# Placing one-hots of a routed decoder layer: choice by choice and contiguous, instead of broadcast with choices innermost

**Profile.** One profiled execution on the slowest core, in us unless ns is written; L12 is line 12 of the kernel. 1 busy time (PEld: TensorE's weight loads), 2 busy tenths in 40 slices (PEclk: granted clock), 3 DMA queues, 4 the chain that ended last, 5 costly groups with the idle time before them and its releaser, 6 DMA issues.

```text
span 856.0 us, 14689 instructions
## 1 busy us (share of the span) xinstructions
PE 832.1 (97%) x4466; PEld 706.5 (83%) x4466; DVE 551.0 (64%) x849; ACT 390.2 (46%) x620; POOL 505.5 (59%) x516
## 2 busy tenths in 40 slices
PE   8999999999999999999999999999999999999995
PEld 7888898888877888888887788888888888888884
DVE  6776767685657788998769775544555544555431
ACT  5333433343133533443652255555655555655552
POOL 2187777786248678864621434666656666656654
PEclk9999999999999999999999999999999999999998
DMA  8634343434118897760210496888999889999866
GB/s 285 215 102 138 107 143 118 148 108 151 47 37 293 282 307 243 238 202 8 98 52 8 139 340 154 212 219 190 190 199 221 200 217 189 193 201 220 208 115 85
DMA packets 69993, 145.90 MB, mean 170 GB/s; under 512 B 11712, under 2 KB 23488, under 8 KB 69824
## 3 DMA queue, kind: packets, MB, share of 16 engines
q1 hardware_dynamic: 52928, 104.90, 37.9%
q0 software_dynamic: 17024, 40.48, 26.1%
HBM read 100.37 MB, written 44.99 MB: 170 GB/s over the span
## 4 chain that ended last, share of the span: by engine, by line
PE 68%; DMA 9%; DVE 8%; issue 6%; POOL 5%; ACT 1%; SPq 1%; POOLq 0%; DVEq 0%; ACTq 0%
PE PS L226 17%; PE PS L228 17%; PE PS L227 16%; PE PS L239 9%; DMA stat_d<-mean_var 4%; PE PS L1796 4%; DMA Tz<-stat_d 3%; POOL prod L392 2%; DVE QY L1189 2%; DMA prod_hl_d<-prod 2%; POOL QY L392 1%; POOL xn L409 1%; PE PS L744 1%; DVE term L1179 1%; PE PS L749 1%
## 5 line engine op out<-in xcount | busy, mean ns | idle before, releaser
L226 PE MATMUL PS<-QY_rounded,wh 128*128 128x512 f32 (+1 forms) x376 | 153.2, 408 | 0.0
L228 PE MATMUL PS<-QY_rounded,wl 128*128 128x512 f32 (+1 forms) x376 | 145.7, 388 | 0.0
L1511 POOL DMA_INDIRECT out_y<-QY,idy x72 | 114.4, 1589 | 44.7 <-ACT QY L1605 33.8
L227 PE MATMUL PS<-QY_rounded,wh 128*128 128x512 f32 (+1 forms) x312 | 120.1, 385 | 0.0
L2067 DVE TENSOR_TENSOR hTl<-hh,hTh 128x512 fp32r<-128x512 f32 (+1 forms) x39 | 27.5, 704 | 107.5 <-ACT hTh L1586 107.5
L1488 POOL DMA_INDIRECT xg<-xs_d,idx x64 | 77.1, 1204 | 28.8 <-issue 14.2
L228 PEld LDWEIGHTS PS<-QY_rounded,wl 128*128 128x128 f32 x376 | 70.6, 188 | 15.1
L226 PEld LDWEIGHTS PS<-QY_rounded,wh 128*128 128x128 f32 x376 | 71.1, 189 | 11.0
L1082 POOL TENSOR_TENSOR term<-Y,Q 128x768 f32<-128x768 f32 x32 | 59.7, 1866 | 31.6 <-PE PS L239 10.6
L1605 ACT ACTIVATE QY<-PS,WPOS 128x512 f32<-128x512 f32 x76 | 52.3, 688 | 55.3 <-PE PS L228 55.3
L2049 DVE TENSOR_TENSOR wl<-ws,wh 128x1024 fp32r<-128x1024 f32 x57 | 69.9, 1225 | 9.5 <-ACT wh L1594 9.4
(11 more groups left out here) (256 smaller groups left out, 2120.3 us busy)
## 6 DMA issues: line engine op xcount, KB each, us to landing
ws<-in_gu_w SPq DMA_DIRECT2D x38, 512.0 KB, 5.5
prod_hl_d<-QY SPq DMA_DIRECT2D x18, 576.0 KB, 3.6
ws<-in_dn_w SPq DMA_DIRECT2D x20, 512.0 KB, 6.8
C<-in_ctx SPq DMA_DIRECT2D x32, 256.0 KB, 5.4
odd_high<-prod_hl_d SPq DMA_DIRECT2D x12, 576.0 KB, 5.7
odd_low<-prod_hl_d SPq DMA_DIRECT2D x12, 576.0 KB, 5.8
Tz<-kpad_d SPq DMA_DIRECT2D x20, 256.0 KB, 5.3
xs_d<-xn SPq DMA_DIRECT2D x16, 256.0 KB, 2.0
```

Source lines behind the costliest of these rows:

```text
L226: pe.matmul(out_, lh, rh, start=first, stop=False)
L227: pe.matmul(out_, lh, rl, start=False, stop=False)
L228: return pe.matmul(out_, ll, rh, start=False, stop=last)
L1511: nc.gpsimd.indirect_dma_start(out=out, out_offset=bass.IndirectOffsetOnAxis(ap=idy[:, t:t + 1], axis=0), in_=yo[:, t], in_offset=None, co ...
```

**Old kernel.**

| what | value |
|---|---|
| median of three runs | 857.2 us |
| span of the profiled execution | 856.0 us |
| TensorE (PE) busy | 832.1 us, 97% |
| DVE busy | 551.0 us, 64% |
| ACT busy | 390.2 us, 46% |
| POOL busy | 505.5 us, 59% |
| chain that ended last | PE 68%, DMA 9%, DVE 8%, issue 6%, POOL 5% |
| between 463 and 483 us: busy | PE 19.02, DVE 16.84, ACT 1.85, POOL 2.54 us of 20 |
| granted TensorE clock between 463 and 483 us | 1.00 |

**Reference program.**

```python
logits = x @ gate_weight.T
scores = jax.nn.sigmoid(logits)
...
_, sel = jax.lax.top_k(masked, TOP_K)          # 4 of 16 experts for each token
w = jnp.take_along_axis(scores, sel, axis=1)
...
def body(acc, inp):
    g, u, d, we = inp
    y = jax.nn.silu(x @ g.T) * (x @ u.T) @ d.T
    return (acc + we[:, None] * y, None)
...
out = _moe(x, w, sel, gate_proj, up_proj, down_proj)
shared = jax.nn.silu(x @ shared_gate.T) * (x @ shared_up.T) @ shared_down.T
return (out + shared).reshape(B, S, H)
```

**Change tried.** The one-hots of the four choices lie one after the other, each contiguous, in the same buffers. For each tile and choice, one `tensor_scalar` compares a new row of 128 numbers (`iota_c`) with that choice's low part, and another compares it with the column and multiplies by the token's number. The scalars are read per partition from LOW, HIF and tok; LOW and HIF are now f32. The separate column one-hot, its buffer and its semaphore go. ScalarE makes `iota_c` in one more operation ahead of the routing.

```diff
-        LOW, HIF = (sb(n, [P, NT, TOPK], F16) for n in ("LOW", "HIF"))
+        LOW, HIF = (sb(n, [P, NT, TOPK]) for n in ("LOW", "HIF"))
+        iota_c = sb("iota_c", [P, P], F16)
...
-        lowhot = [Tzh[k // 2][:, k % 2] for k in range(HOT)]
-        colhot = [C2h[k // 2][:, k % 2] for k in range(HOT)]
-        colval = [prodh[:, k] for k in range(HOT)]
+        lowhot = [Tzh[k // 2][:, k % 2].rearrange("p n r -> p (n r)").rearrange("p (r n) -> p r n", r=TOPK) for k in range(HOT)]
+        colval = [prodh[:, k].rearrange("p n r -> p (n r)").rearrange("p (r n) -> p r n", r=TOPK) for k in range(HOT)]
...
+                act.activation(iota_c[:], free[:], ACT.Copy).then_inc(iota_done, 1)
...
-                        mm = pe.matmul(PS[:, 5, 0:NCOL], lowhot[p][:, :, r], colval[p][:, :, r],
+                        mm = pe.matmul(PS[:, 5, 0:NCOL], lowhot[p][:, r], colval[p][:, r],
...
-                def columns(t):
+                def rows(t):
                     p = t % HOT
                     if t >= HOT:
                         wait_apart(dve, hot_used, t - HOT + 1)
-                    dve.tensor_tensor(colhot[p][:], iota_r[:, 0:NCOL], HIF[:, t].unsqueeze(1).broadcast_to([P, NCOL, TOPK]),
-                                      ALU.is_equal).then_inc(col_hot, 1)
-
-                def rows(t):
-                    p = t % HOT
-                    dve.tensor_tensor(lowhot[p][:], iota_r[:], LOW[:, t].unsqueeze(1).broadcast_to([P, P, TOPK]),
-                                      ALU.is_equal).then_inc(low_hot, 1)
+                    for r in range(TOPK):
+                        one = dve.tensor_scalar(lowhot[p][:, r], iota_c[:], LOW[:, t, r:r + 1], None, ALU.is_equal)
+                    one.then_inc(low_hot, 1)
 
                 def values(t):
                     p = t % HOT
-                    wait_apart(dve, col_hot, t + 1)
-                    dve.tensor_scalar(colval[p][:].rearrange("p n r -> p (n r)"), colhot[p][:].rearrange("p n r -> p (n r)"),
-                                      tok[:, t:t + 1], None, ALU.mult).then_inc(val_hot, 1)
+                    for r in range(TOPK):
+                        one = dve.tensor_scalar(colval[p][:, r], iota_c[:, 0:NCOL], HIF[:, t, r:r + 1], tok[:, t:t + 1],
+                                                ALU.is_equal, ALU.mult)
+                    one.then_inc(val_hot, 1)
 
                 def one_hots(t):
-                    columns(t)
                     rows(t)
                     values(t)
 
+                dve.wait_ge(iota_done, 2)
                 for t in range(HOT):
                     one_hots(t)
```

More of the change, by code:

```diff
@@ L1351, in decoder_program @@
         sel_done, we_done, count_ps = sem("sel_done"), sem("we_done"), sem("count_ps")
-        low_hot, col_hot, hot_used, idx_ready = sem("low_hot"), sem("col_hot"), sem("hot_used"), sem("idx_ready")
+        low_hot, hot_used, idx_ready = sem("low_hot"), sem("hot_used"), sem("idx_ready")
         w_in5 = [sem("gate_up0_in"), sem("gate_up1_in"), sem("down_in")]
```

**Effect.** Change in run time: +1.2%.

The changed kernel takes 865.16 us (median of six runs, 862.88 to 869.56) against 856.41 us before (median of six). The ratio is 1.0123, with a 95% interval of 1.0102 to 1.0144: slower by 8.7 to 12.3 us. The profiled execution has a span of 867.8 us against 856.0 us; it is the slowest of the six, so the trace shows 11.8 us of difference.

A forecast was written before the change was run, and what follows sets the result against it. TensorE was taken to set the end. DVE's one-hots add 0.6 us per tile, about 9.6 us over sixteen tiles; the 3.0 us of slack absorb part, leaving about 7 us on the path: 864 us, range 857 to 869.

The forecast's parts named there:

- The price of the new operations: DVE's one-hots: 4 x 0.16 + 4 x 0.21 = 1.5 us per tile, 0.6 us more than before.
- TensorE waits, and shorter matmuls gain nothing: Placing matmuls: TensorE waits for DVE at nearly every tile, about 7 us on the path; shorter matmuls gain nothing.
- The 3.0 us of slack absorb part: DVE's 3.02 us wait for the placing matmuls absorbs part of about 9.6 us, leaving about 7 us.
- The rival: DVE's one-hots: free scalar operands give 0.88 us per tile, matmuls up to 3 us back, about 854 us; faster: 0.14.

**Why the prediction was right in its time and wrong in one step.**

The main cause of the measured slowdown (865.16 us against 856.41, ratio 1.0123) is that each of the eight short operations reads one or two scalars per partition from memory, and that costs more than the shorter stream saves. With constants in place of these scalars (which leaves the routed contribution out), and the same operations, shapes and matmuls, the kernel took 854.95 us against 855.5 before, ratio 0.9982 (0.9957 to 1.0006): nothing of the slowdown is left.

- **The price of the new operations: right.** The prediction estimated 0.16 us for an operation with one scalar and 0.21 us for one with two, 1.5 us per tile. The trace shows 0.165, 0.22 and 1.55 us. The estimate came from the fixed part of two old operations, a multiply with one scalar and a layernorm with two. A slip in it did no harm: the 0.20 us row it took for 64 f32 elements is of int32, and 64 f32 elements took 0.22 us.
- **TensorE waits, and shorter matmuls gain nothing: right.** TensorE's wait for the column values grew from 0.9 to 9.3 us, and it went on after the last placing 7.6 us later than before, where about 7 were forecast.
- **"The 3.0 us of slack absorb part": wrong.** The prediction let DVE's wait for the placing matmuls, 3.02 us before the change, absorb part of DVE's delay, with TensorE's placing as the only way to the end. That wait was slack of that path only, and the placing alone would have brought the 7.6 us. A second path starts at the same last one-hot: GpSimd waits for it, then does two hidden parts of the shared expert, ScalarE rounds one, DVE subtracts, and some 8.4 us later TensorE's next step that waits for ScalarE (the gated step) starts. Before, ScalarE's rounding ended at 483.46 us (482.83 + 0.63), 0.07 us before DVE took it up at 483.53 us: no slack. So the delay of the last one-hot, 9.8 us from the first one, arrives whole at the gated step (28.69 us after the first one-hot before, 38.50 after the change). With only the rows made by one broadcast operation again, the last one-hot came 4.8 us later than before and the gated step 4.8 us later, though the slack should have left about 2.4; the kernel took 864.17 us against 855.5 before.
- **The lower clock: not foreseen.** The wait of 2.83 us ahead of that step (0.78 before the change) is followed by some 3.4 us at 1.2 GHz, which cost 1.6 us in the profiled execution: from there to TensorE's second transposes of gathered rows it took 8.12 us against 6.49. With GpSimd started earlier the wait was 0.71 us, the granted clock stayed at 1.00 and the same work took 6.48 us. In the changed kernel, delay and lower clock together make 9.8 + 1.6 = 11.4 of the 11.8 us by which the spans differ.
- **The rival, that scalars cost nothing and the kernel gets up to 3 us faster: wrong.** One scalar from memory added 54 ns to an operation and two added 113. With constants the stage did shrink, by 1.8 us.

That 864 us came so close to 865.16 was partly luck. The prediction started from 857.2 us where the median of six is 856.41, and added about 7 us where the medians differ by 8.75 and the interval is 8.7 to 12.3. DVE's full delay, 9.6 us by the prediction's own estimate, lies in that interval; 7 us does not.

What stays open: how much the lower clock adds in the executions that were not profiled, since single executions of one kernel differ by several us (853.19 to 861.18 before).

**What to carry to other kernels.**

Price a short VectorE operation by its fixed part and by the scalars that it reads before its elements: here 0.10 us with constants, 0.165 with one scalar from memory, 0.22 with two, at 124 or 128 f16 elements each. One broadcast operation over all four choices (0.33 us) beat four operations with a scalar each (0.66 us). When an engine off the bottleneck gets slower, follow every consumer of its last result: the slack that one wait shows holds for that path alone.

**What the runs showed of the hardware that was not expected.**

- **The moving operand's stride, not the weights'.** In the placing matmuls the column values are the moving operand and the row one-hots the weights. Four of them took 0.61 us before, when both had a step of four elements, 0.38 with both contiguous, and 0.39 with strided weights and contiguous values. The means for one matmul agree: 291, 229 and 221 ns. The weight load stayed at 115 ns where the weights were strided (117 before, 102 with both contiguous). Strided values with contiguous weights were not run.
- **GpSimd held VectorE up for as long as it worked.** When GpSimd started its two operations early, beside the row one-hots, they ran from 482.69 to 483.98 us and from 483.94 to 485.22. VectorE got one operation done beside each of them: two row operations of the usual 0.24 us lasted 1.38 and 1.31 us and came to their end at 484.03 and 485.26 us, 0.05 and 0.04 us behind GpSimd's, which were not slowed (1.29 and 1.28 us). So letting GpSimd start early cost as much as it saved.
